# A mixture-of-experts transformer layer on one core: the lists of expert jobs built with merged comparisons, and one shared projection moved around the last router logits

## The chip, the cores and the metric

The kernel runs on one core of one Trainium2 chip. The metric is the device time in microseconds (us) from the start of the program to its end. Times inside the program come from one profiled execution; they count from the first instruction.

## The reference, cut to what matters

The layer takes `x` (2 sequences of 1,024 tokens of 256 values). It has two halves: linear attention with decay, and a feed-forward part with 16 experts, of which each token uses 4, plus one shared expert.

```python
h = _layernorm(x, axis=-1) * (1 + ca) + sa
x = x + ga * _L0_attn_ref(h, ...)                 # 16 heads of 16, chunks of 128 tokens
h = _layernorm(x, axis=-1) * (1 + cb) + sb
x = x + gb * _L0_ffn_ref(h, ...)

# in _L0_ffn_ref, x is h as 2048 rows of 256
router_logits = x @ gate_w.T                      # 16 logits a token
routing_probs = softmax(router_logits)
topk_w, topk_idx = top_k(routing_probs, 4)
topk_w = topk_w / topk_w.sum(axis=-1, keepdims=True)
shared = (silu(x @ Wg.T) * (x @ Wu.T)) @ shared_down.T    # inner width 704
shared = shared * sigmoid(x @ shared_gate_vec.T)
sparse = sum over experts e: (silu(x @ gate_e.T) * (x @ up_e.T)) @ down_e.T * weight of e   # inner width 176
return shared + sparse
```

## The kernel before, in words

The 2,048 tokens are 16 tiles of 128 (`NT` = 16). Everything is written out by hand: one instruction list for each engine, with semaphores between them. There is no planner; an engine does its list in order, and a wait holds all that is behind it on the same engine.

**Attention.** A loop over steps `s` from 0 to 23 treats tile after tile in a software pipeline. Each engine has its own list of stages in a step. The last stages belong to the router: for tile `s - 7` TensorE computes the logits (`router_logits`, L1357) from the transposed rows `h2T`, VectorE copies them (`copy_logits`, L938), and takes the top experts, their index and a one-hot mask (L944 to L972). In the last steps, when there are fewer tiles left, TensorE fills in the shared expert's first projection for tiles 0 to 3 (`hidden_fill`, L1375 and L1366); ACT applies the silu and a copy, GpSimd multiplies the two (`s_hid`, L701), in six blocks `m`. Five blocks have 128 rows, the last a tail of 64. On GpSimd blocks 4 and 5 come last, after the second norm of the last tile. `route_tables` (L977 to L979) makes constants on VectorE in step 7, just before `mask_scores` (L860).

**Between attention and jobs.** `count_tokens` (L1424 to L1429) sums the masks with 32 small bf16 matmuls: one with 256 columns, fifteen with 240 down to 16 columns (1,920 in sum), sixteen with 16. From the counts VectorE works out for each token and choice the slot in the list of its expert (L1030 to L1044): `slot_blk`, the number of the job (79 jobs, `NJ`), and `slot_row`, the row in it. Then the lists are turned around by matmuls. For each of 64 pairs of tile and choice, VectorE writes two one-hot operands: `row_hot` (128 x 128, L1050), which is `row_value` = 1 + p/128 of the token's partition p where the column is `slot_row`, and `blk_hot` (128 x 79, L1051), which is 2^(1+q) where the column is `slot_blk`, q being the pair's number. The product adds in PSUM, for every row and job, a number whose exponent and leading bits tell the pair and the partition. `place_tokens(t)` (L1435) does the four matmuls of tile t as soon as VectorE has written its eight operands (`hot_done`). After the last one VectorE decodes the sums to `token_of` and `choice_of` (L1055 to L1061).

TensorE's list in this stretch: `count_tokens`; `shared_out(0)`, the shared expert's second projection for tiles 0 to 3 (`shared_down`, L1442, five blocks a tile, and `shared_down_tail`, L1446); eight rounds of one half of `shared_hidden(1, ..)` and `place_tokens` of two tiles; the rest of `shared_hidden(1)`; `shared_out(1)`; then the jobs.

**Jobs.** 79 jobs, each 128 gathered rows through one expert, in a pipeline over TensorE, ACT, VectorE and GpSimd (gather and scatter by indirect DMA). The sums over choices, and the rest of the shared expert, follow.

Of the kernel before, what the change touches and what calls it, by code (L numbers as in the profile page):

```python
# [61 lines left out]
def build(nc, x, Wq, Wk, Wv, Wo, Wg1, Wg2, norm_w, c, wmod, router_w, expert_gu, expert_d, shared_gu, shared_d,  # L62
# [4 lines left out]
    with ExitStack() as ctx, ExitStack() as attention, ExitStack() as routing:  # L67
# [3 lines left out]
        def sem(name):  # L71
            return ctx.enter_context(nc.semaphore(name))
# [16 lines left out]
        token_id = sb("token_id", [P, 1])  # L89
        row_value = sb("row_value", [P, 1])  # L90
        before = sb("before", [P, P], BF16)
        ones = sb("ones", [P, P], BF16)
# [128 lines left out]
        slot_blk = rt("slot_blk", [P, NQ])  # L221
        slot_row = rt("slot_row", [P, NQ])
        row_hot = rt("row_hot", [P, NT, TOPK, P], BF16)
# [54 lines left out]
        hot_done, tokens_ready, tokens_done, experts_done = sem("hot_done"), sem("tokens_ready"), sem("tokens_done"), sem("experts_done")  # L278
        gates_done = sem("gates_done")
        s_gu_ready, s_silu_done, s_up_done, s_hid_done, s_y_ready, s_y_done = (sem("s_gu_ready"), sem("s_silu_done"), sem("s_up_done"), sem("s_hid_done"),  # L280
# [338 lines left out]
        def _(pool):  # L619
# [3 lines left out]
            pool.memset(ones[:, :], 1.0).then_inc(iota_done, 1)  # L623
            pool.memset(one_row[:, :], 1.0).then_inc(iota_done, 1)
            pool.memset(half_neg[:, :], -0.5).then_inc(zeros_set, 1)
            for b in range(B):
# [134 lines left out]
        def _(dve):  # L761
# [196 lines left out]
            def choice_onehot(k):  # L958
                if not live(k):
                    return  # L960
                dve.wait_ge(choice_done, k + 1)
                if k == 0:
                    dve.wait_ge(iota_done, 5)
                dve.tensor_tensor(onehot[:, row_tile(k), :, :], iota_f[:, 0:E].unsqueeze(1).to_broadcast([P, TOPK, E]),
                                  choice[:, row_tile(k), :].unsqueeze(2).to_broadcast([P, TOPK, E]), ALU.is_equal).then_inc(onehot_done, 1)
# [8 lines left out]
            def route_tables(k):  # L974
                if live(k, 0, 0):
                    dve.wait_ge(iota_done, 5)
                    dve.tensor_copy(iota_b[:, :], iota_f[:, :]).then_inc(before_done, 1)  # L977
                    dve.tensor_scalar(before[:, :], iota_f[:, :], token_id[:, 0:1], None, ALU.is_gt).then_inc(before_done, 1)
                    dve.tensor_scalar(row_value[:, :], token_id[:, :], 1.0 / P, 1.0, ALU.mult, ALU.add).then_inc(before_done, 1)  # L979

            for s in range(NT + 8):
# [63 lines left out]


            for t in range(NT):
                for k in range(TOPK):
                    q = t * TOPK + k
                    dve.tensor_scalar(row_hot[:, t, k, :], iota_b[:, :], slot_row[:, q:q + 1], row_value[:, 0:1], ALU.is_equal, ALU.mult)  # L1050
                    last = dve.tensor_scalar(blk_hot[:, t, k, :], iota_b[:, 0:NJ], slot_blk[:, q:q + 1], 2.0 ** (1 + q), ALU.is_equal, ALU.mult)  # L1051
                last.then_inc(hot_done, 1)
# [79 lines left out]
        def _(pe):  # L1132
# [246 lines left out]
            def hidden_fill(k, i):  # L1379
# [6 lines left out]
                shared_hidden(0, i // 2, [i % 2])  # L1386

            for s in range(NT + 8):
                project_vg(s - 2)
# [8 lines left out]
                modulate_rows(s - 2, 2)  # L1398
                modulate_rows(s - 2, 3)
                router_logits(s - 7)  # L1400
                hidden_fill(s - 3, 1)
                new_state(s - 3)
# [36 lines left out]

            def shared_down(q, t):  # L1440
                for m in range(SF):
                    pe.matmul(down_bank(q, t), s_hid[:, m, t * P:(t + 1) * P], ws_d[:, m, :], start=(m == 0), stop=False)  # L1442

            def shared_down_tail(q, t):
                rows = slice(ST * (t % 2), ST * (t % 2 + 1))
                pe.matmul(down_bank(q, t), s_hid[rows, SF, t // 2 * P:(t // 2 + 1) * P], ws_d[rows, SF, :],  # L1446
                          start=False, stop=True).then_inc(s_y_ready, 1)

            def shared_out(q):
                if q >= EARLY:  # L1450
                    pe.wait_ge(ye_done, NJ)
                pe.wait_ge(s_hid_done, (q + 1) * SM - 1)
                for t in range(2):
                    y_bank_free(q, t)
                    shared_down(q, t)
                pe.wait_ge(s_hid_done, (q + 1) * SM)
                for t in range(2):
                    shared_down_tail(q, t)
                for t in range(2, SHARED_T):
                    y_bank_free(q, t)  # L1460
                    shared_down(q, t)
                for t in range(2, SHARED_T):
                    shared_down_tail(q, t)

            def y_bank_free(q, t):
                if q < EARLY:
                    at_least(pe, s_y_done, q * SHARED_T + t - 1)
                elif q > EARLY:
                    pe.wait_ge(result_done, finished_count(q - 1, "o", t))
# [123 lines left out]
```

## Time and profile before

| | us |
|---|---|
| median of 3 runs | 535.25 (535.09 to 535.73) |
| the profiled execution's own time | 535.01 |
| its span, first to last instruction | 533.2 |
| TensorE busy with matmuls | 494.5 (93% of the span) |
| VectorE busy | 305.1 (57%) |
| GpSimd busy | 326.5 (61%) |
| ACT busy | 209.2 (39%) |
| mean granted TensorE clock | 0.981 |

How to read it: the table has means over three stages. The attention takes the time up to about 205 us, the stretch with the lists 205 to 258 us, the jobs and sums the rest. Between first and last instruction lie 533.2 us; 1.8 us more are around them.

### The profile page before, as it was taken

The numbers are of one execution on the slowest core, as the hardware profiler recorded it, in microseconds if no ns is written. First come the engines' busy times: TensorE is split into PE (matmuls) and PEld (weight loads), VectorE is DVE, ScalarE is ACT, GpSimd is POOL, SyncE is SP. The second block draws the span as 40 slices with busy tenths as digits, with TensorE's granted clock in tenths as the row PEclk, the third lists the DMA queues.
The fourth block names the chain that finished last, engine by engine and source line by source line (L and its number), as shares of the span: only waits on it lengthen the run. The fifth ranks groups of instructions, "written<-read, shape, count | busy, mean of one in ns | idle before, by whom it ended". The sixth has DMA issues, their size and how long they took to land.

```text
span 533.2 us, 9731 instructions
## 1 busy us (share of the span) xinstructions
PE 494.5 (93%) x2778; PEld 325.8 (61%) x2778; DVE 305.1 (57%) x882; ACT 209.2 (39%) x552; POOL 326.5 (61%) x342
## 2 busy tenths in 40 slices
PE   4998999999997987988999999999999999999936
PEld 3455666666665545645677777777777767546424
DVE  1489999998999346995122232222222222058996
ACT  2364665565654342243233333343343333330210
POOL 2336988787886562024477777777777777553350
PEclk9999999999999997999999999999999999999968
DMA  9991000000000005600233333233333333157451
GB/s 268 363 377 68 11 12 20 13 11 21 11 12 22 10 20 101 129 0 20 60 104 105 98 104 106 98 109 100 101 106 101 109 100 100 51 186 236 132 176 59
DMA packets 30070, 51.06 MB, mean 96 GB/s; under 512 B 6523, under 2 KB 21771, under 8 KB 29899
## 3 DMA queue, kind: packets, MB, share of 16 engines
q0 software_dynamic: 9888, 29.11, 17.4%
q1 hardware_dynamic: 18203, 18.73, 11.6%
q10 hardware_dynamic: 1936, 2.65, 1.6%
q8 instruction: 26, 0.43, 0.3%
q14 instruction: 17, 0.14, 0.1%
HBM read 35.93 MB, written 14.55 MB: 95 GB/s over the span
## 4 chain that ended last, share of the span: by engine, by line
PE 72%; DVE 14%; issue 5%; POOL 4%; DMA 3%; ACT 1%; SPq 0%; DVEq 0%; POOLq 0%
PE score_bank L1492 17%; PE score_bank L1375 8%; PE y_bank L1510 6%; PE o_bank L1510 6%; PE x_bank L1196 5%; PE v_bank L1210 4%; PE score_bank L1485 3%; DVE row_hot L1050 3%; PE o_bank L1265 2%; PE score_bank L1239 2%; PE y_bank L1326 2%; DVE blk_hot L1051 2%; PE o_bank L1442 2%; PE x_bank L1501 2%; PE v_bank L1501 1%
## 5 line engine op out<-in xcount | busy, mean ns | idle before, releaser
L1078 DVE TENSOR_TENSOR hid<-sg,score_bank 128x176 f32<-128x176 f32 x79 | 26.6, 337 | 154.2 <-ACT sg L592 154.2
L1492 PE MATMUL score_bank<-w_gu,xeT 128*128 x316 | 106.8, 460 | 0.7 <-ACT xeT L588 0.7
L734 POOL DMA_INDIRECT y_rows<-ys,choice_of x79 | 78.0, 987 | 30.0 <-issue 20.4
L729 POOL DMA_INDIRECT xg<-h_rows,token_of x79 | 76.8, 972 | 28.9 <-issue 23.2
L1375 PE MATMUL score_bank<-h2T,ws_gu 128*128 128x512 f32 x160 | 73.1, 598 | 1.7 <-issue 1.7
L1492 PEld LDWEIGHTS score_bank<-w_gu,xeT 128*128 128x128 f32 x316 | 53.8, 190 | 17.6 <-issue 0.9
L668 POOL TENSOR_TENSOR rms<-ss_eps,half_neg 128x16 f32<-128x16 f32 x16 | 46.6, 2910 | 20.4 <-DVE ss_eps L899 20.2
L701 POOL TENSOR_TENSOR s_hid<-s_silu,s_up 128x512 f32<-128x512 f32 (+1 forms) x24 | 28.5, 1195 | 42.2 <-ACT s_up L534 40.1
L1375 PEld LDWEIGHTS score_bank<-h2T,ws_gu 128*128 128x128 f32 x160 | 29.1, 190 | 31.4 <-issue 31.2
L592 ACT ACTIVATE sg<-score_bank 128x176 f32<-128x176 f32 x79 | 25.0, 317 | 57.9 <-PE score_bank L1492 57.9
L1510 PE MATMUL o_bank<-w_d,hidT 88*128 x160 | 41.2, 379 | 0.0
L1510 PE MATMUL y_bank<-w_d,hidT 88*128 x156 | 40.1, 379 | 0.0
L860 DVE TENSOR_TENSOR probs_all<-score_bank,decay_t 128x512 f32<-128x512 f32 x64 | 39.6, 680 | 0.0
L1196 PE MATMUL x_bank<-w_qk,hT 128*128 128x512 f32 x64 | 31.6, 618 | 0.6 <-ACT hT L433 0.6
L1485 PE MATMUL score_bank<-ident,xg 128*128 128x128 f32 x158 | 30.5, 275 | 0.6 <-DMA xg<-h_rows,token_of 0.5
L650 POOL TENSOR_TENSOR rope_b<-qk,rope_t 128x256 f32<-128x256 f32 x16 | 17.7, 1109 | 21.3 <-ACT qk L442 21.3
L588 ACT COPY xeT<-score_bank 128x256 f32<-128x256 f32 x79 | 29.6, 377 | 1.4 <-PE score_bank L1485 0.6
L1210 PE MATMUL v_bank<-w_vg,hT 128*128 128x512 f32 x64 | 30.1, 593 | 0.0
L1442 PE MATMUL o_bank<-ws_d,s_hid 128*128 128x256 f32 x60 | 18.6, 470 | 10.8 <-issue 8.8
L1510 PEld LDWEIGHTS o_bank<-w_d,hidT 88*128 88x128 f32 x160 | 27.2, 190 | 2.3
L1510 PEld LDWEIGHTS y_bank<-w_d,hidT 88*128 88x128 f32 x156 | 26.5, 190 | 2.1
L1485 PEld LDWEIGHTS score_bank<-ident,xg 128*128 128x128 f32 x158 | 21.6, 142 | 10.1 <-DMA xg<-h_rows,token_of 2.8
(191 smaller groups left out, 919.3 us busy)
## 6 DMA issues: line engine op xcount, KB each, us to landing
y<-y_rows POOLq DMA_DIRECT2D x16, 512.0 KB, 4.9
w_gu<-in_expert_gu SPq DMA_DIRECT2D x1, 5632.0 KB
w_d<-in_expert_d SPq DMA_DIRECT2D x1, 2816.0 KB
h_rows<-h SPq DMA_DIRECT2D x16, 128.0 KB, 1.7
out_rows<-result SPq DMA_DIRECT2D x16, 128.0 KB, 1.7
x_all<-in_x SPq DMA_DIRECT2D x2, 640.0 KB, 8.9
ws_gu<-in_shared_gu SPq DMA_DIRECT2D x2, 640.0 KB, 8.8
xg<-h_rows,token_of POOLq DMA_INDIRECT x79
```

The source lines that it names most:

```text
L588: act.copy(xeT[u % 2][:, :, :], bank[u % 2][:, 0:D].rearrange("p (k t) -> p k t", k=KC)).then_inc(xeT_done, 1)
L668: pool.tensor_tensor(rms[k % B][:, :], ss_eps[k % B][:, :], half_neg[:, :], ALU.pow).then_inc(rms_done, 1)
L729: pool.indirect_dma_start(xg[s % 4][:, :], None, h2_rows, bass.IndirectOffsetOnAxis(ap=token_of[:, s:s + 1], axis=0)).then_inc(gathered[s ...
L734: pool.indirect_dma_start(y_rows, bass.IndirectOffsetOnAxis(ap=choice_of[:, s:s + 1], axis=0), ys[s % 4][:, :], None).then_inc(y_stored[s ...
L860: dve.tensor_tensor(probs[k % B][:, g], score_bank[g][:, :, :], decay_t[:, g, :, :], ALU.mult).then_inc(probs_done, 1)
L1196: last = pe.matmul(x_bank[:, :], hT[k % B][:, c, :], w_qk[:, c, :], start=(c == 0), stop=(c == KC - 1))
L1210: last = pe.matmul(v_bank[:, :], hT[k % B][:, c, :], w_vg[:, c, :], start=(c == 0), stop=(c == KC - 1))
L1375: last = pe.matmul(bank[2 * (m % 2) + g], ws_gu[:, k, g, m * P:(m + 1) * P], h2T[:, k, q * 512:(q + 1) * 512], start=(k == 0), stop=(k == ...
L1442: pe.matmul(down_bank(q, t), s_hid[:, m, t * P:(t + 1) * P], ws_d[:, m, :], start=(m == 0), stop=False)
L1485: last = pe.transpose(bank[u % 2][:, k * P:(k + 1) * P], xg[u][:, k * P:(k + 1) * P], ident[:, :])
L1492: last = pe.matmul(bank[2 + (u + 1) % 2][:, 0:2 * I_E], xeT[(u + 1) % 2][:, k, :], w_gu_flat[:, bass.ds(e * (KC * 2 * I_E) + k * 2 * I_E, ...
L1510: last = pe.matmul(bank[6 + (u + 1) % 2][:, 0:D], hidT[(u + 1) % 2][:, h, :], w_d_flat[:, bass.ds(e * (2 * D) + h * D, D)], start=(h == 0) ...
```

## The change

Two parts.

*Operands of the lists.* `slot_row` becomes bf16. The four `row_hot` operands of a tile are written by one `tensor_tensor` comparison of 4 x 128 columns, without a value. The value moves to `blk_hot`, which is now multiplied by `hot_value[:, q]`, one number per partition and pair: 2^(1+q) * (1 + p/128). `hot_value` is made once: GpSimd writes the integers 128 + q, VectorE shifts them left by 23 bits (as bits of an f32 that is 2^(1+q)) and multiplies them by `row_value`; both are in `route_tables`.

*The first shared down projection.* The five blocks of `shared_down(0, 0)` leave `shared_out(0)`. `down_fill` does blocks 0 and 1 just before the last tile's `router_logits`, and blocks 2 to 4 just after it. It waits for five `s_hid` blocks and for what else uses `o_bank`. `count_tokens` follows, and `shared_out(0)` begins with tile 1's blocks.

```diff
+        power_bits = sb("power_bits", [P, NQ], I32)
+        hot_value = sb("hot_value", [P, NQ])
...
-        slot_row = rt("slot_row", [P, NQ])
+        slot_row = rt("slot_row", [P, NQ], BF16)
...
+            pool.iota(power_bits[:, :], [[1, NQ]], base=128, channel_multiplier=0).then_inc(iota_done, 1)
...
                     dve.tensor_scalar(row_value[:, :], token_id[:, :], 1.0 / P, 1.0, ALU.mult, ALU.add).then_inc(before_done, 1)
+                    dve.tensor_scalar(power_bits[:, :], power_bits[:, :], 23, None, ALU.logical_shift_left).then_inc(hot_steps, 1)
+                    dve.wait_ge(hot_steps, 1)
+                    dve.wait_ge(before_done, 3)
+                    dve.tensor_scalar(hot_value[:, :], power_bits[:, :].bitcast(F32), row_value[:, 0:1], None, ALU.mult).then_inc(hot_steps, 1)
...
+            dve.wait_ge(hot_steps, 2)
             for t in range(NT):
+                dve.tensor_tensor(row_hot[:, t, :, :], iota_b[:, :].unsqueeze(1).to_broadcast([P, TOPK, P]),
+                                  slot_row[:, t * TOPK:(t + 1) * TOPK].unsqueeze(2).to_broadcast([P, TOPK, P]), ALU.is_equal)
                 for k in range(TOPK):
                     q = t * TOPK + k
-                    dve.tensor_scalar(row_hot[:, t, k, :], iota_b[:, :], slot_row[:, q:q + 1], row_value[:, 0:1], ALU.is_equal, ALU.mult)
-                    last = dve.tensor_scalar(blk_hot[:, t, k, :], iota_b[:, 0:NJ], slot_blk[:, q:q + 1], 2.0 ** (1 + q), ALU.is_equal, ALU.mult)
+                    last = dve.tensor_scalar(blk_hot[:, t, k, :], iota_b[:, 0:NJ], slot_blk[:, q:q + 1], hot_value[:, q:q + 1], ALU.is_equal, ALU.mult)
                 last.then_inc(hot_done, 1)
...
+            def shared_down(q, t, blocks=range(SF)):
+                for m in blocks:
+                    pe.matmul(down_bank(q, t), s_hid[:, m, t * P:(t + 1) * P], ws_d[:, m, :], start=(m == 0), stop=False)
...
+            def down_fill(k, blocks):
+                if not live(k, LAST):
+                    return
+                pe.wait_ge(s_hid_done, SM - 1)
+                pe.wait_ge(o_copied, NT)
+                pe.wait_ge(qd_done, CARRIED)
+                pe.wait_ge(qkT_done, 2 * NT)
+                shared_down(0, 0, blocks)
...
+                down_fill(s - 7, (0, 1))
                 router_logits(s - 7)
+                down_fill(s - 7, (2, 3, 4))
...
                 for t in range(2):
-                    y_bank_free(q, t)
-                    shared_down(q, t)
+                    if (q, t) != (0, 0):
+                        y_bank_free(q, t)
+                        shared_down(q, t)
...
             def y_bank_free(q, t):
+                if (q, t) == (0, 1):
+                    pe.wait_ge(logits_done, NT)
```

## Rows read from the trace of the kernel before

**Rows 1.** Chain that ended last, 196 to 262 us: start us, us, what.
```profile
213.80 0.31 DVE row_hot L1050
...
214.27 0.22 DVE row_hot L1050
...
226.58 1.31 DVE row_hot L1050
...
240.93 0.05 issue
```

**Rows 2.** Timeline of TensorE, mixed stage: start us, us, what [idle before <-releaser].
```profile
221.70 1.99 PE L1375 MATMUL score_bank<-h2T,ws_gu 128*128 128x512 f32 x4
...
234.32 1.95 PE L1375 MATMUL score_bank<-h2T,ws_gu 128*128 128x512 f32 x4
...
240.97 0.33 PE L1435 MATMUL x_bank<-blk_hot,row_hot 128*128 128x79 bf16 x4 [0.72 <-DVE blk_hot L1051]
```

**Rows 3.** Timeline of GpSimd, 195 to 245 us.
```profile
202.71 1.94 POOL L701 TENSOR_TENSOR s_hid<-s_silu,s_up 128x512 f32<-128x512 f32 x2
226.57 1.26 POOL L701 TENSOR_TENSOR s_hid<-s_silu,s_up 128x512 f32<-128x512 f32 x1 [21.92 <-ACT s_up L534]
...
240.87 1.26 POOL L701 TENSOR_TENSOR s_hid<-s_silu,s_up 128x512 f32<-128x512 f32 x1 [4.63 <-ACT s_up L534]
```

**Rows 4.** Single lines of VectorE: duration ns least/median/most, first and last start us.
```profile
L1050 DVE TENSOR_SCALAR row_hot<-iota_b,slot_row,row_value x64: 299/303/1395, 213.8 to 240.5; 128x128 bf16<-128x128 bf16 x64
...
L1051 DVE TENSOR_SCALAR blk_hot<-iota_b,slot_blk x64: 229/235/1259, 214.0 to 240.7; 128x79 bf16<-128x79 bf16 x64
...
L964 DVE TENSOR_TENSOR onehot<-iota_f,choice x16: 213/722/750, 80.1 to 205.9; 128x64 bf16<-128x64 f32 x16
...
L812 DVE TENSOR_SCALAR mod_rows<-mod_rows x2: 285/285/285, 30.9 to 45.7; 128x256 f32<-128x256 f32 x2
...
L1104 DVE TENSOR_SCALAR xg<-y,weight x8: 346/350/1181, 472.0 to 519.4; 128x256 f32<-128x256 f32 x8
```

**Rows 5.** Timeline of TensorE, shared down projection of tiles 0 and 2.
```profile
208.70 4.45 PE L1442 MATMUL o_bank<-ws_d,s_hid 128*128 128x256 f32 x10
...
216.56 2.42 PE L1442 MATMUL o_bank<-ws_d,s_hid 128*128 128x256 f32 x10 [0.62 <-ACT acc L611]
```

**Rows 6.** Timelines of TensorE and VectorE around the last logits and counts.
```profile
201.80 0.53 PE L1357 MATMUL y_bank<-w_r,h2T 128*128 128x32 f32 x4
...
202.36 0.17 DVE L938 COPY logits<-y_bank 128x17 f32<-128x17 f32 x1 [1.48 <-PE y_bank L1357]
...
204.95 0.17 DVE L938 COPY logits<-y_bank 128x17 f32<-128x17 f32 x1
...
206.43 0.39 PE L1424 MATMUL v_bank<-mask,before 128*128 128x256 bf16 x1 [1.54 <-DVE mask L972]
...
208.88 0.17 DVE L1030 TENSOR_SCALAR count_i<-v_bank 128x16 int32<-128x16 f32 x1 [2.30 <-PE v_bank L1429]
```

**Rows 7.** Windows: stretch, us, busy (x) of PE, PEld, DVE, ACT, POOL, granted clock, DMA share, GB/s.
```profile
168.00:174.00 6.00, 3.39 (x28) 2.13 (x29) 5.23 (x19) 1.51 (x5) 3.65 (x3) 1.00 0.06 22
202.00:206.00 4.00, 1.34 (x9) 0.94 (x8) 3.33 (x13) 2.08 (x6) 2.62 (x3) 1.00 0.35 94
206.00:212.00 6.00, 5.57 (x40) 4.77 (x41) 3.42 (x12) 0.00 (x0) 0.00 (x0) 0.50 0.75 134
```

**Rows 8.** Timelines in the attention: step 7, and an early `rope_a` (L828).
```profile
39.02 2.90 POOL L668 TENSOR_TENSOR rms<-ss_eps,half_neg 128x16 f32<-128x16 f32 x1 [2.40 <-DVE ss_eps L899]
...
41.58 0.68 DVE L828 TENSOR_TENSOR rope_a<-qk,rope_t 128x512 f32<-128x512 f32 x1
...
75.30 3.01 POOL L668 TENSOR_TENSOR rms<-ss_eps,half_neg 128x16 f32<-128x16 f32 x1 [1.26 <-DVE ss_eps L899]
...
75.52 2.47 DVE L860 TENSOR_TENSOR probs_all<-score_bank,decay_t 128x512 f32<-128x512 f32 x4
...
79.96 0.32 PE L1265 MATMUL o_bank<-probs_all,v 128*32 128x128 f32 x4
```

More of the change, by code:

```diff
@@ L278, in build @@
         hot_done, tokens_ready, tokens_done, experts_done = sem("hot_done"), sem("tokens_ready"), sem("tokens_done"), sem("experts_done")
-        gates_done = sem("gates_done")
+        gates_done, hot_steps = sem("gates_done"), sem("hot_steps")
         s_gu_ready, s_silu_done, s_up_done, s_hid_done, s_y_ready, s_y_done = (sem("s_gu_ready"), sem("s_silu_done"), sem("s_up_done"), sem("s_hid_done"),
@@ L962, in choice_onehot @@
                 if k == 0:
-                    dve.wait_ge(iota_done, 5)
+                    dve.wait_ge(iota_done, 6)
                 dve.tensor_tensor(onehot[:, row_tile(k), :, :], iota_f[:, 0:E].unsqueeze(1).to_broadcast([P, TOPK, E]),
@@ L975, in route_tables @@
                 if live(k, 0, 0):
-                    dve.wait_ge(iota_done, 5)
+                    dve.wait_ge(iota_done, 6)
                     dve.tensor_copy(iota_b[:, :], iota_f[:, :]).then_inc(before_done, 1)
@@ L1386, in hidden_fill, with shared_down_tail @@
                 shared_hidden(0, i // 2, [i % 2])
+            def shared_down(q, t, blocks=range(SF)):
+                for m in blocks:
+                    pe.matmul(down_bank(q, t), s_hid[:, m, t * P:(t + 1) * P], ws_d[:, m, :], start=(m == 0), stop=False)
+            def shared_down_tail(q, t):
+                rows = slice(ST * (t % 2), ST * (t % 2 + 1))
+                pe.matmul(down_bank(q, t), s_hid[rows, SF, t // 2 * P:(t // 2 + 1) * P], ws_d[rows, SF, :],
+                          start=False, stop=True).then_inc(s_y_ready, 1)
+            def down_fill(k, blocks):
[6 more added lines that the diff above has]
+                shared_down(0, 0, blocks)
             for s in range(NT + 8):
@@ L1438, in place_tokens @@
                     last.then_inc(tokens_ready, 1)
[L1440 to L1447, printed above, removed]
             def shared_out(q):
```

## The prediction

> **What bounds the kernel now.** I read the page first, then the chain that ended last between 196 and 262 us, then the timelines of TensorE, VectorE and GpSimd in that stretch, then single lines for the price of each form. By the page TensorE is the bound in the mean. That share is no guide here: both edits sit in the 40 us between the attention and the expert jobs, and there the chain is another. It runs on VectorE for 27.13 us, from the first `row_hot` at 213.80 to the end of the last `blk_hot` at 240.93, and goes back to TensorE only then [rows 1]. TensorE starts the mixed stage (`shared_hidden(1)` with `place_tokens`) at 221.70 and waits for `blk_hot` near its end, 0.72 us for the last tile alone [rows 2]. So in this stage the list of jobs decides, and time that TensorE wins ahead of it becomes waiting, until VectorE is faster than TensorE's own pace. From 241.30 (0.33 us after 240.97) on TensorE goes through, so the time of the kernel follows the end of VectorE's loop one for one.
>
> How far could TensorE run ahead? It goes eight rounds of a hidden half and two tiles placed; from 221.70 to 234.32 are six in 12.62, 2.10 us each. Unheld from 221.70 they would end at about 238.8; they end at 241.30 [rows 2]. So 2.5 us is the most that a faster VectorE alone could give, and more only if TensorE starts earlier too.
>
> **The loop of hot rows.** From the pair at 214.27 to the one at 226.58 are 33 pairs in 12.31 us, 0.373 us a pair, 1.49 us a tile, 23.9 us for 16 tiles. The other 3.2 us are three stalls of 1.0 to 1.1 us, where an instruction takes up to 1.40 us instead of 0.30 while GpSimd runs an `s_hid` product. Three such products begin inside the loop, the first at 226.57; the fourth comes at 240.87, when the last `blk_hot` is already under way [rows 1, 3, 4].
>
> The edit replaces four `row_hot` by one `tensor_tensor` over 512 elements, and gives every `blk_hot` a second per-partition scalar. Prices:
> - Four `row_hot`: 0.303 long, and the next instruction starts some 0.08 before the end of one, so 4 x 0.2215 = 0.886 us a tile removed.
> - The comparison: no bf16 `tensor_tensor` of this size is in the trace. An f32 one of 512 (`rope_a`) lasts 0.68, and four in a row (`probs_all`) take 2.47, 0.60 each start to start [rows 8]: one element per cycle, one end. The other end is two per cycle, 0.267 us less, 0.33. A small one with the same kind of broadcast (`onehot`, 64 elements) lasts 0.213 at the least, the price of one element per cycle as well, though its inputs are f32 [rows 4]. I take 0.605.
> - `blk_hot`: a pointer scalar is not free. 256 f32 elements by an immediate take 0.285, by a pointer 0.350 [rows 4], so some 0.06 us. `row_hot` has the very form of the new `blk_hot`, with two pointers, and costs 0.2215 for 128 elements; 79 elements are 0.013 less if it handles four a cycle, thus 0.209. Adding 0.063 to today's 0.152 gives 0.2155. I take 0.209, the row of that form. Four cost 0.836, against 0.608 now.
>
> New tile: 0.605 + 0.836 = 1.44 us against 1.494, so the loop gains 16 x 0.053 = 0.85 us (0.43 with the higher price of `blk_hot`). Of the 0.28 us a tile that the merged comparison saves, 0.23 is paid back to the second pointer. The three stalls stay, since the same products still fall inside the loop.
>
> A rule on the comparison: the Trainium skill, "VectorE: DVE Perf Modes" (the perf-mode tier table), gives a bf16 `tensor_tensor` two elements per cycle, while "Vector Engine (DVE) Microarchitecture Reference" of the Trainium skill (5.1 Performance modes) tells of one element read 16 times as a source of a two-source instruction with 2-byte operands, which ran at one. `slot_row` is read in that way, each value 128 times. By the first the loop would gain 5.1 us, by the second 0.85; no row here decides it.
>
> **The split projection.** The new first condition is `s_hid` block 4. GpSimd's pair of products starts at 202.71, and its first, 1.26 long, ends at 203.97 [rows 3]. So TensorE begins blocks 0 and 1 at 204.02. Ten matmul records, five blocks, take 2.42 us at full clock [rows 5], of which some 0.16 is the last one's length beyond the next start: 0.226 a record, 0.90 for two blocks. Queued behind them are the last logits, which start at 204.93. VectorE copied logits 0.56 us after such a start (201.80 to 202.36), thus at 205.49; before, it did so at 204.95, held by its own queue [rows 6]. All that VectorE has behind it (top experts, index, choice, mask), and `count_tokens`, which waits for the masks, comes 0.54 us later: +0.54. Blocks 2 to 4 (1.36 us) run from 205.4 to 206.8, before the masks (206.97); they cost nothing. Were the masks ready earlier, the counts would be late by what sticks out.
>
> What it buys. TensorE was busy 1.34 of the 4 us from 202 to 206; then its granted clock fell to the lower of its two levels (1.2 GHz), 0.50 from 206 to 212 [rows 7]. With the blocks it is busy from 204.02 on without a gap, about 2.7 of these 4 us. A stretch of 3.39 in 6 us kept the full clock [rows 7], so I expect it to stay. Then the counts run at 2.4 GHz. They take 2.45 us from the first matmul (206.43) to VectorE's `count_i` (208.88) [rows 6], of which 256 + 1,920 columns at the lower level are 1.81 us and would be 0.91; the last sixteen matmuls of 16 columns may give 0.1 more. Gain on VectorE's path 0.91 to 1.01, taken 0.95.
>
> For TensorE itself, five blocks leave the stretch behind the counts, where they ran at the lower clock (4.45 us with the last one's length, 4.28 without) [rows 5]. The mixed stage would start near 221.70 + 0.54 - 0.95 - 4.28 = 217.0. By itself this is worth nothing: TensorE catches up with VectorE's tiles after some four rounds, at about 226 us, and follows them from there. Its wait in this stage grows from 2.5 to about 6 us.
>
> **The rest.** One `iota` more at the start of GpSimd's queue, before the first rows of `x` are there: nothing. Two small VectorE instructions and two waits join `route_tables`, ahead of `mask_scores` at 75.52; by my estimate 0.4 us together. The probabilities behind them are complete at 77.99 and first read by TensorE at 79.96 [rows 8]: nothing, with 0.4 as the other end. The wait for `hot_steps` ahead of the loop: 0.03. `slot_row` as bf16: nothing.
>
> **Sum**, against the profiled execution's 535.01: +0.54 - 0.95 + 0.03 - 0.85 = -1.23, so 533.8; the median of 535.25 goes to **534.0**.
>
> **Rivals.**
> - *The comparison takes two elements a cycle.* Tile 0.34 + 0.84 = 1.18; the loop ends at 235.4, 5.5 us earlier than now. TensorE, from 217.0 with eight rounds, would be done at about 234.2, so VectorE still just decides: 529.7. For it: all operands are 2 bytes wide. Against: the innermost step of 0. 12%.
> - *The clock falls all the same*, or the counts don't gain by it: +0.54 + 0.03 - 0.85 = -0.28, 535.0. Against: the busy shares above. 10%.
> - *A fourth stall.* The fourth `s_hid` product follows from the end of tile 13 (a hidden half, an ACT copy, then GpSimd) and starts 0.06 us ahead of the loop's end now; the last `blk_hot` has started 0.2 us before it. Two tiles take 2.99 us now and 2.88 then, so it still misses; with tiles of more than about 1.55 us one instruction would be caught, and 1.05 of stall leaves -0.2: 535.1. Here I also put a spill of the 0.4 us from the attention. 12%.
> - *Slower: the new shift waits for GpSimd.* At 75.30 GpSimd begins `rms`, 3.01 us long [rows 8]. If the shift of `power_bits` (one source, 64 elements) is shut out until 78.31, as products shut `row_hot` out, `mask_scores` of that step ends at about 80.9, TensorE is held by 0.9 us, and VectorE carries 2.5 us into the next steps. Up to 2.5 us in all: 536.5. It decides from a wait of some 1.5 us on. Against it: `rope_a` at 41.58 started inside such an `rms` (39.02 to 41.92) and took its usual 0.68 [rows 8]; but that one has two sources. 8%. The Trainium skill, "SBUF — State Buffer" (SBUF: two separate sides), states an exclusive lock that a GpSimd instruction holds for its whole length; the row of `rope_a` speaks against that for `rms`.
>
> **Chances.** The forecast as summed has 58%, with its own range 532.1 to 534.9 (a second pointer at half its price makes the loop 1.9 us shorter; the higher price and 0.4 from the attention leave -0.4). The range 532.1 to 535.7 takes in the clock and the fourth stall with some spill, and leaves out the first and the last rival, 20%. What a measurement of this kernel can tell from no change is 0.2%, 1.07 us. The forecast lies just beyond it: of its 58% I put 36 on faster, 22 on the same. Faster 0.36 + 0.12 = 0.48; same 0.22 + 0.10 + 0.10 = 0.42; slower 0.08 + 0.02 = 0.10.
>
> **What would show it.** `row_hot` x16 at 0.69 us (0.42: first rival); `blk_hot` at 0.29 instead of 0.235; a tile at 1.44; the last logits copied 0.5 us later after their transposes; granted clock 1.00 from 206 on; `count_i` 1.5 us behind the first count; the loop from 213.4 to 239.7 with three stalls; the idle time in front of `place_tokens` up to about 6 us. The prediction is wrong if the pointer costs nothing, if the comparison runs at another rate, or if the attention's steps grow longer.

## The result, and the profile after

The changed kernel takes 539.05 us (median of 8 runs, 536.82 to 541.26), the kernel before on the same chip 535.70 (8 runs, 535.05 to 537.76): a ratio of 1.0059, 95% interval 1.0036 to 1.0083. It is slower by 3.4 us, and both the 534.0 that I forecast and the upper end of my range, 535.7, are missed. The profiled execution took 539.09 us, with a span of 536.9 (before: 533.2).

Since every instruction has its time in the trace, the difference can be cut up at marks that both kernels have. All durations in us:

| from, to | before | after | difference |
|---|---|---|---|
| start, first scores on TensorE | 29.5 | 29.9 | +0.4 |
| scores of step 7, scores of step 8 (other steps are equal to 0.03) | 9.71 | 11.18 | **+1.47** |
| last scores, last logits on TensorE | 35.02 | 37.77 | **+2.75** |
| last logits, `count_i` | 4.60 | 3.63 | -0.97 |
| `count_i`, first `row_hot` | 4.92 | 4.91 | 0 |
| the loop of hot rows | 27.12 | 26.05 | -1.07 |
| end of the loop, first job on TensorE | 16.89 | 16.90 | 0 |
| first job, end of the span | 275.4 | 276.45 | +1.05 |

The first and the last line are not the change's: over the twelve kernels of this study the first scores start between 29.1 and 30.5, and the stretch from the first job to the end varies between 275.1 and 276.5, in no relation to the edits that I can see. What is left is a gain of 2.04 behind the last logits and a loss of 4.22 ahead of them. Of that loss 0.7 was forecast (the blocks ahead of the logits); for the other 3.5 I had written "nothing".

**Where I had looked.** The split projection on TensorE and what VectorE makes of the logits and the counts; against [rows 5, 6]:

```profile
207.98 1.13 PE L1399 MATMUL o_bank<-ws_d,s_hid 128*128 128x256 f32 x4 [0.78 <-POOL s_hid L704]
208.94 0.53 PE L1366 MATMUL y_bank<-w_r,h2T 128*128 128x32 f32 x4
209.31 1.54 PE L1399 MATMUL o_bank<-ws_d,s_hid 128*128 128x256 f32 x6
211.00 0.28 PE L1453 MATMUL v_bank<-mask,before 128*128 128x256 bf16 x1
...
221.19 1.99 PE L1384 MATMUL score_bank<-h2T,ws_gu 128*128 128x512 f32 x4
...
243.59 0.33 PE L1464 MATMUL x_bank<-blk_hot,row_hot 128*128 128x79 bf16 x4 [0.62 <-DVE blk_hot L1060]
```

```profile
209.51 0.18 DVE L941 COPY logits<-y_bank 128x17 f32<-128x17 f32 x1 [0.53 <-PE y_bank L1366]
...
212.57 0.17 DVE L1037 TENSOR_SCALAR count_i<-v_bank 128x16 int32<-128x16 f32 x1 [1.41 <-PE v_bank L1458]
```

The logits wait behind two blocks and are copied 0.57 after their start. From the first count (211.00) to `count_i` it is 1.57 instead of 2.45, since the clock is full now: windows of after, with the columns of [rows 7].

```profile
172.00:176.00 4.00, 1.44 (x13) 0.70 (x6) 3.49 (x11) 1.14 (x4) 2.90 (x1) 1.00 0.03 6
176.00:178.00 2.00, 2.00 (x4) 0.86 (x3) 0.42 (x2) 0.00 (x0) 0.00 (x0) 0.63 0.00 0
178.00:180.00 2.00, 2.00 (x5) 1.01 (x3) 0.00 (x0) 1.08 (x2) 0.27 (x1) 0.51 0.00 0
...
206.00:212.00 6.00, 4.59 (x36) 3.63 (x36) 3.97 (x16) 2.04 (x6) 2.61 (x3) 1.00 0.50 110
```

The two lines of the loop (least/median/most ns), against [rows 4], and GpSimd's products, against [rows 3]:

```profile
L1056 DVE TENSOR_TENSOR row_hot<-iota_b,slot_row x16: 675/682/691, 217.5 to 242.0; 128x512 bf16<-128x512 bf16 x16
...
L1060 DVE TENSOR_SCALAR blk_hot<-iota_b,slot_blk,hot_value x64: 291/297/1250, 218.1 to 243.2; 128x79 bf16<-128x79 bf16 x64
```

```profile
226.06 1.90 POOL L704 TENSOR_TENSOR s_hid<-s_silu,s_up 128x512 f32<-128x512 f32 x1 [17.45 <-ACT s_up L536]
...
243.58 1.26 POOL L704 TENSOR_TENSOR s_hid<-s_silu,s_up 128x512 f32<-128x512 f32 x1 [5.05 <-ACT s_up L536]
```

A product that runs alone takes 1.26; those in the loop take longer and hold one `blk_hot` each, up to 1.25. The fourth comes at 243.58, after the loop's end at 243.53: three stalls, as before.

**Where I had not looked.** Step 7 on VectorE, first of before, then of after:

```profile
75.52 2.47 DVE L860 TENSOR_TENSOR probs_all<-score_bank,decay_t 128x512 f32<-128x512 f32 x4
...
78.39 0.60 DVE L879 SCALAR_TENSOR_TENSOR state<-state,decay_s_t,state_new 128x128 f32<-128x128 f32 x2
78.91 0.69 DVE L956 CAST choice<-top_i 128x4 f32<-128x4 uint32 x1
...
80.11 0.21 DVE L964 TENSOR_TENSOR onehot<-iota_f,choice 128x64 bf16<-128x64 f32 x1
...
80.54 0.41 DVE L916 TENSOR_TENSOR x_all<-y_bank,x_all 128x256 f32<-128x256 f32 x1
```

```profile
75.97 0.18 DVE L983 TENSOR_SCALAR power_bits<-power_bits 128x64 int32<-128x64 int32 x1
76.19 0.25 DVE L986 TENSOR_SCALAR hot_value<-power_bits,row_value 128x64 f32<-128x64 f32 x1
76.36 2.48 DVE L863 TENSOR_TENSOR probs_all<-score_bank,decay_t 128x512 f32<-128x512 f32 x4
...
79.23 1.49 DVE L882 SCALAR_TENSOR_TENSOR state<-state,decay_s_t,state_new 128x128 f32<-128x128 f32 x2
80.64 0.69 DVE L959 CAST choice<-top_i 128x4 f32<-128x4 uint32 x1
...
81.84 0.75 DVE L967 TENSOR_TENSOR onehot<-iota_f,choice 128x64 bf16<-128x64 f32 x1
...
82.80 0.41 DVE L919 TENSOR_TENSOR x_all<-y_bank,x_all 128x256 f32<-128x256 f32 x1
```

And GpSimd's products over the same stretch, before and after:

```profile
78.67 0.90 POOL L650 TENSOR_TENSOR rope_b<-qk,rope_t 128x256 f32<-128x256 f32 x1 [0.36 <-ACT qk L442]
79.53 1.38 POOL L652 TENSOR_TENSOR rope_b<-qk,rope_t 128x256 f32<-128x256 f32 x1
```

```profile
79.12 0.72 POOL L653 TENSOR_TENSOR rope_b<-qk,rope_t 128x256 f32<-128x256 f32 x1 [0.36 <-ACT qk L444]
79.80 0.77 POOL L655 TENSOR_TENSOR rope_b<-qk,rope_t 128x256 f32<-128x256 f32 x1
```

Read the durations, not the idle times: neither VectorE nor GpSimd shows a wait for the other here. Before, VectorE begins the two state updates 0.28 ahead of GpSimd's first product; they take 0.60, and it is GpSimd that is stretched (0.90 and 1.38). After, the two new instructions put VectorE 0.40 later against its step (the sum that I had estimated), so the product begins 0.11 ahead of the state update. Now GpSimd runs at its own 0.72 and 0.77, and VectorE is stretched: 1.49 for the state update (+0.89), 0.75 for `onehot` (+0.54). (`choice`, of 4 elements, is stretched in both kernels: 0.69, where it takes 0.16 in step 11 of the kernel before.) With the first 0.40 that makes `x_all` 1.8 later in its step. TensorE's router logits wait for it; before, then after:

```profile
81.75 0.63 PE L1357 MATMUL y_bank<-w_r,h2T 128*128 128x32 f32 x4
```

```profile
83.36 0.60 PE L1366 MATMUL y_bank<-w_r,h2T 128*128 128x32 f32 x4 [1.10 <-DVE x_all L919]
```

Before, they start 0.80 behind the end of `x_all` (80.95), with no wait; after, 0.15 behind it. So 0.65 us of the delay were spare time, and 1.17 reach TensorE. Behind the logits its next transposes (`oP`) start 1.48 after them instead of 1.21, and the scores are 1.47 late. So 0.40 us of work cost 1.47 us of the step.

The second loss is just behind the last scores: TensorE before, then after.

```profile
173.39 1.96 PE L1375 MATMUL score_bank<-h2T,ws_gu 128*128 128x512 f32 x4 [1.65 <-issue]
175.18 1.03 PE L1326 MATMUL y_bank<-w_og,oT 128*128 128x256 f32 x4
```

```profile
175.65 2.88 PE L1384 MATMUL score_bank<-h2T,ws_gu 128*128 128x512 f32 x4 [2.00 <-issue]
178.32 1.83 PE L1335 MATMUL y_bank<-w_og,oT 128*128 128x256 f32 x4
```

TensorE idles 0.35 longer ahead of the first `hidden_fill` (2.00 for 1.65), and then its clock falls to the lower level for 3.4 us (granted clock 0.63 and 0.51 in the two windows above; before it was 1.00 in both). The matmuls take 0.92 and 0.80 longer. Of the 2.75 in the table, 0.35 are the idle time and 0.71 the blocks ahead of the logits (so much they take in experiment 3, which has them and no fall of the clock); the other 1.69 are the clock.

### The profile page after: what moved, and what is told of

It is laid out like the page before. It is cut to its first block, busy times and chain, and to the rows that moved or that the text cites. A ratio compares the mean times of both kernels' runs of the same rounds, so it can differ in the third digit from the quotient of the medians.

```text
span 536.9 us, 9693 instructions
## 1 busy us (share of the span) xinstructions
PE 496.2 (92%) x2778; PEld 324.9 (61%) x2778; DVE 304.7 (57%) x836; ACT 209.3 (39%) x552; POOL 327.3 (61%) x343
## 4 chain that ended last, share of the span: by engine, by line
PE 41%; POOL 23%; issue 17%; DVE 15%; DMA 3%; ACT 1%; SPq 0%; POOLq 0%; DVEq 0%
POOL y_rows L737 9%; POOL xg L732 9%; PE score_bank L1384 7%; PE x_bank L1205 4%; PE v_bank L1219 3%; DVE blk_hot L1060 3%; PE score_bank L1515 3%; PE o_bank L1274 2%; PE y_bank L1335 2%; PE score_bank L1248 2%; PE o_bank L1399 2%; DVE row_hot L1056 2%; DVE probs_all L863 1%; PE y_bank L1399 1%; PE y_bank L1366 1%
## 5 line engine op out<-in xcount | busy, mean ns | idle before, releaser
L704 POOL TENSOR_TENSOR s_hid<-s_silu,s_up 128x512 f32<-128x512 f32 (+1 forms) x24 | 29.8, 1248 | 39.9 <-ACT s_up L536 37.9
L524 ACT ACTIVATE s_silu<-score_bank 128x512 f32<-128x512 f32 x20 | 11.9, 597 | 41.9 <-PE score_bank L1384 33.3
L1399 PE MATMUL o_bank<-ws_d,s_hid 128*128 128x256 f32 x60 | 16.9, 433 | 11.8 <-issue 8.9
```

What stands on the lines that cost most here:

```text
L704: pool.tensor_tensor(s_hid[:, m, 0:n], s_silu[m % 2][:, 0:n], s_up[m % 2][:, 0:n], ALU.mult).then_inc(s_hid_done, 1)
```

## The experiments

They come in three groups (1 to 4, 5 to 8, 9 and 10), each on its own chip and with runs of the kernel before on the same chip, by which its ratios are formed. The medians of the kernel before are 537.16, 536.61 and 535.82 in them, so between groups only ratios should be compared. The ratios are the recorded ones of all runs; they aren't quotients of the medians, and differ from those by up to 0.002.

**1. The constants made later.** The changed kernel, with its two constants computed where VectorE waits for the counts anyway:

```diff
 (route_tables)
-                    dve.tensor_scalar(power_bits[:, :], power_bits[:, :], 23, None, ALU.logical_shift_left).then_inc(hot_steps, 1)
...
-                    dve.tensor_scalar(hot_value[:, :], power_bits[:, :].bitcast(F32), row_value[:, 0:1], None, ALU.mult).then_inc(hot_steps, 1)
 (behind shared_gate)
+            dve.tensor_scalar(power_bits[:, :], power_bits[:, :], 23, None, ALU.logical_shift_left).then_inc(hot_steps, 1)
...
+            dve.tensor_scalar(hot_value[:, :], power_bits[:, :].bitcast(F32), row_value[:, 0:1], None, ALU.mult).then_inc(hot_steps, 1)
             dve.wait_ge(counts_ready, 1)
```

> The changed kernel with its two constant instructions taken out of step 7 and put where VectorE waits for the counts. Theory (step 7 pushes the state update into the GpSimd product, and the phase shift then lets the clock fall at the end of the attention): step 7 to 8 is back at 9.71 us, the logits of the last tile come about 3.5 us earlier than in the changed kernel, the loop still takes 26.1 us, and the time is the kernel before less 1.2 us, 534.0 to 534.8. Rival (the split projection is what costs): no gain, 538 to 539. Rival (merged operands cost): also 538 to 539.

Measured: 536.09 us (12 runs, 534.86 to 537.37), ratio 0.9987 (0.9969 to 1.0004); the kernel before had 537.16 in this group. Step 7 is back at 9.71, the idle time at 1.65, the count takes 1.57 and the loop 26.06. The clock still fell at 174 us in the profiled execution, so the last logits come 1.9 us earlier than in the changed kernel and not 3.5, and my idea that the delay of step 7 makes the clock fall is out. The intervals of the two ratios don't overlap: the constants in the attention made the change slower. What the rest of it gives is -0.7 us by the ratio, with an interval of -1.7 to +0.2 that takes in nothing; I had expected -1.2.

**2. The constants alone.** The kernel before, with `power_bits` and `hot_value` made in `route_tables` and read by nothing.

> The kernel before with nothing but the iota and the two constant instructions in step 7, whose result nobody reads. Theory: TensorE's step 7 to 8 takes some 11.2 us instead of 9.71, state in that step takes 1.5 us instead of 0.6, and the kernel is slower by 1.5 us, by 3.5 us where the clock falls at the end of the attention as well: 537 to 539. Rival (split or operands cost): the same as before, 535.2 to 535.8.

Measured: 539.16 (11 runs, 538.11 to 541.85), ratio 1.0053 (1.0032 to 1.0074). Step 7 takes 11.19, the state update 1.49, `onehot` 0.75, and the idle time is 2.01; the clock fell at 175 us. Two instructions whose result nobody reads bring everything that was lost in the attention.

**3. The split alone.** The kernel before, with `down_fill`, `shared_out` and `y_bank_free` as changed.

> The kernel before with only the first down projection split around the last logits. Theory: logits 0.5 us later, counts at full clock 0.95 us faster, so VectorE's loop starts 0.4 us earlier and the kernel is 0.4 us faster, 535.3 beside 535.7. Rival (the split costs): 537 or more.

Measured: 536.76 (12 runs, 535.29 to 538.20), ratio 0.9999 (0.9981 to 1.0017). Windows of this kernel:

```profile
202.00:206.00 4.00, 2.71 (x16) 2.23 (x16) 2.94 (x11) 2.02 (x6) 2.59 (x3) 1.00 0.40 100
206.00:212.00 6.00, 5.27 (x50) 3.86 (x49) 4.25 (x15) 0.50 (x2) 0.00 (x0) 1.00 0.73 134
```

TensorE is busy 2.71 of 4 us (I had said about 2.7) and the clock stays at 1.00. The counts start 0.62 later against the last scores and take 1.57, 0.88 less: 0.26 us to the good on the path, where I had 0.4. That is below what a median of runs shows here.

**4. The operands alone.** The changed kernel without the split, constants late as in 1.

> The kernel before with only the merged comparison and the value in blk_hot, constants made where VectorE waits for the counts. Theory: the loop takes 26.1 us instead of 27.1, counts still at the lower clock, 1.0 us faster than before, 534.7. Rival (merged operands cost): 537 or more.

Measured: 537.02 (12 runs, 534.94 to 538.03), ratio 0.9993 (0.9975 to 1.0012). The 1.0 us that I expected don't stand clear of the noise. The loop takes 26.16, the count 2.45 as before. The clock fell at 174 us here too, in a kernel that has neither the constants in the attention nor the split, and by the time of the counts again (granted clock 0.75 from 206 to 212).

**5. The constants behind the state update.** I took the state update, which the delay pushes behind GpSimd's product, for the place of the loss, and tried the kernel before with the constants in step 8 right behind it:

```diff
                 update_state(s - 4)
+                hot_constants(s - 8)
                 statistics(s - 5, 2, [6, 7])
```

> The kernel before with the iota and the two constant instructions (unread), not in step 7 ahead of mask_scores but in step 8 right behind the state update. Theory (the cost is the state update pushed into GpSimd's rope product): state takes 0.60 us again, step 7 is back at 9.71, and what is left of the cost is under 0.5 us in step 8; time within 0.5 us of the kernel before of the same call. Rival (0.4 us more on VectorE anywhere in the attention costs 1.5 us, because VectorE is full): 1.5 us slower, as the run with the constants alone.

Measured: 538.97 (6 runs, 538.50 to 539.30), ratio 1.0046 (1.0028 to 1.0064). The expectation fell: the step takes 11.29, no less. VectorE shows why.

```profile
78.71 0.60 DVE L882 SCALAR_TENSOR_TENSOR state<-state,decay_s_t,state_new 128x128 f32<-128x128 f32 x2
79.23 0.74 DVE L979 TENSOR_SCALAR power_bits<-power_bits 128x64 int32<-128x64 int32 x1
80.01 0.65 DVE L982 TENSOR_SCALAR hot_value<-power_bits,row_value 128x64 f32<-128x64 f32 x1
```

The state update is quick again, but now the constants themselves take 0.74 and 0.65, where they took 0.18 and 0.25 in the changed kernel, and `onehot` is held as there (0.74). So it isn't one instruction that is at fault. Four products of GpSimd stand in a row from 79 to 82.5 us, and four short instructions of VectorE that begin inside one (the two constants, `choice`, `onehot`) are stretched by 0.40 to 0.58 us each, while `rope_a`, which begins 0.13 ahead of one, takes its 0.68. What is added here begins inside a product itself.

**6. One constant.** The kernel before with the shift alone in `route_tables` (`hot_value` isn't made).

> The kernel before with the iota and only the first of the two instructions, the shift of 64 integers, in step 7. It delays VectorE by 0.1 us. Theory of the collision: in the trace of before the second half of the state update starts some 0.02 us ahead of GpSimd's product (78.65 beside 78.67), so even 0.1 us throws it behind: state 1.3 to 1.5 us in step 8, step 7 of 10.9 to 11.2, time 1.2 to 1.5 us over before. Rival (cost in proportion to the added work): step 7 at 9.8 to 10.1, time 0.1 to 0.4 us over.

Measured: 536.47 (12 runs, 535.26 to 537.78), ratio 1.0002 (0.9988 to 1.0016). The step takes 10.46, +0.75, between the numbers of both theories. The state update takes 1.07, `onehot` 0.74:

```profile
78.35 1.07 DVE L882 SCALAR_TENSOR_TENSOR state<-state,decay_s_t,state_new 128x128 f32<-128x128 f32 x2
...
80.54 0.74 DVE L967 TENSOR_TENSOR onehot<-iota_f,choice 128x64 bf16<-128x64 f32 x1
```

`probs_all` is 0.11 later in its step, and the advance of the state update on the first product is 0.18 instead of 0.28. That quarter of the delay brings half the loss: of the state update's two instructions the second is caught, which starts at 78.61, 0.09 behind the product (a stretch of 0.47 for 0.89), then `onehot`. `x_all` is 1.11 later, 0.65 of it spare. The later idle time is 1.65 here, so one instruction doesn't bring that part.

**7. The block operand merged instead.** From 1, with the roles changed: `row_hot` keeps its four `tensor_scalar`, which have two pointers anyway, and takes `hot_value` as the second; the four `blk_hot` of 79 columns become one comparison of 316. `slot_blk` is now bf16, `slot_row` f32 again.

```diff
             for t in range(NT):
-                dve.tensor_tensor(row_hot[:, t, :, :], iota_b[:, :].unsqueeze(1).to_broadcast([P, TOPK, P]),
...
                 for k in range(TOPK):
                     q = t * TOPK + k
-                    last = dve.tensor_scalar(blk_hot[:, t, k, :], iota_b[:, 0:NJ], slot_blk[:, q:q + 1], hot_value[:, q:q + 1], ALU.is_equal, ALU.mult)
+                    dve.tensor_scalar(row_hot[:, t, k, :], iota_b[:, :], slot_row[:, q:q + 1], hot_value[:, q:q + 1], ALU.is_equal, ALU.mult)
+                last = dve.tensor_tensor(blk_hot[:, t, :, :], iota_b[:, 0:NJ].unsqueeze(1).to_broadcast([P, TOPK, NJ]),
+                                         slot_blk[:, t * TOPK:(t + 1) * TOPK].unsqueeze(2).to_broadcast([P, TOPK, NJ]), ALU.is_equal)
```

> The changed kernel with constants late and the parts of the operands exchanged: row_hot keeps its four instructions with two pointers and takes hot_value as the second, blk_hot becomes one comparison of 4 x 79. Price of a pointer 0.06, of the comparison one element per cycle: tile 4 x 0.2215 + 0.40 = 1.29 us against 1.43 in the changed kernel; loop 23.7 us, 2.4 us less than with constants late (26.06), place_tokens 2.4 us earlier, time 2.4 us below the run with constants late: 533.7. Rival (TensorE's own pace becomes the bound first): gain under 1 us.

Measured: 533.41 (6 runs, 532.56 to 534.42), ratio 0.9947 (0.9926 to 0.9968), the kernel before at 536.61. It is faster than the kernel before, clear of the noise, while the changed kernel was slower (1.0059).

```profile
L1058 DVE TENSOR_SCALAR row_hot<-iota_b,slot_row,hot_value x64: 299/304/1304, 215.0 to 238.0; 128x128 bf16<-128x128 bf16 x64
...
L1059 DVE TENSOR_TENSOR blk_hot<-iota_b,slot_blk x16: 471/476/479, 215.9 to 238.2; 128x316 bf16<-128x316 bf16 x16
```

A tile is 1.29 from start to start (1.44 in the changed kernel), the loop 23.64, as expected.

**8. The same without the split.**

> The same exchanged operands, constants late, but the first down projection whole behind the counts as before. VectorE's loop 23.7 us, but it starts 0.35 us later than with the split, and TensorE begins its eight rounds at about 221.7 instead of 217: it would be done at 238.8 at the earliest, VectorE at 237.5. So here TensorE's pace is the bound: 1.2 us slower than with the split. Rival (the split is worth its 0.35 us alone): 0.3 to 0.4 us slower.

Measured: 534.75 (8 runs, 532.21 to 535.22), ratio 0.9952 (0.9931 to 0.9974). I had expected 1.2 us more than in 7. The times don't separate the two (their lowest runs are 532.21 here and 532.56 in 7), the two traces do. TensorE and VectorE of this kernel at the end of the loop:

```profile
240.55 0.47 PE L1462 MATMUL x_bank<-blk_hot,row_hot 128*128 128x79 bf16 x8
```

```profile
239.40 0.47 DVE L1059 TENSOR_TENSOR blk_hot<-iota_b,slot_blk 128x316 bf16<-128x316 bf16 x1
241.05 0.24 DVE L1064 COPY slot_val<-x_bank 128x79 f32<-128x79 f32 x1 [1.18 <-PE x_bank L1462]
```

VectorE is done at 239.87 and waits for TensorE: the last placement ends 71.06 us behind the last scores, against 69.73 in 7. With a loop this short TensorE's own pace decides in this execution, and only then are the five blocks that left its queue worth something on their own. One trace each shows it.

**9. The constants in step 0**, ahead of all steps, in the kernel before (`row_value` too).

> The kernel before with the iota and the constant instructions (unread) in step 0, where VectorE is idle for 6 us; row_value is made there too. Theory (only VectorE's lateness beside GpSimd's products costs): step 7 keeps 9.71 and the time is that of before within 0.2%. The wait of 2.00 us in front of the first hidden fill, which both kernels with the pair of constants in the attention have beside 1.65 in the others, tells what it hangs on: 2.00 here too if it follows the place in VectorE's instruction stream, 1.65 if it follows what happened in step 7. Rival (the instructions cost wherever they are): 1.5 us or more over before.

Measured: 537.03 (12 runs, 534.57 to 538.70), ratio 1.0022 (1.0002 to 1.0041), the kernel before at 535.82. Step 7 and those behind it are as in the kernel before (9.71 or 9.72), the loss of 1.47 is gone. But the idle time is 2.00, with the constants 160 us away from it, and in the profiled execution the clock was at its lower level for 6.8 us from there on (3.4 in the other kernels where it fell). Timelines of VectorE and of TensorE:

```profile
171.14 2.48 DVE L863 TENSOR_TENSOR probs_all<-score_bank,decay_t 128x512 f32<-128x512 f32 x4 [0.26 <-issue]
```

```profile
173.72 3.75 PE L1387 MATMUL score_bank<-h2T,ws_gu 128*128 128x512 f32 x4 [2.00 <-issue]
```

**10. The constants in step 10**, at the same place in the step as in the change, in the kernel before.

> The kernel before with the iota and the two constant instructions (unread) in step 10 ahead of mask_scores, where route_tables is not. Theory (a threshold: route_tables has used up the slack of step 7 already, and 0.4 us alone fit before GpSimd's products): step 10 of at most 10.0 us, time within 0.5 us of before. Rival (any step loses 1.5 us to 0.4 us of work): step 10 of 11.2 us, 1.5 to 2 us over before.

Measured: 535.53 (12 runs, 534.43 to 538.51), ratio 1.0005 (0.9982 to 1.0027). Step 10 takes 9.72 and the state update 0.60: the same two instructions in front of the same four cost nothing there. The rows tell why. VectorE and GpSimd there, first of the kernel before, then of this one:

```profile
107.15 0.60 DVE L879 SCALAR_TENSOR_TENSOR state<-state,decay_s_t,state_new 128x128 f32<-128x128 f32 x2
107.67 0.16 DVE L956 CAST choice<-top_i 128x4 f32<-128x4 uint32 x1
...
108.38 0.75 DVE L964 TENSOR_TENSOR onehot<-iota_f,choice 128x64 bf16<-128x64 f32 x1
...
107.82 1.23 POOL L650 TENSOR_TENSOR rope_b<-qk,rope_t 128x256 f32<-128x256 f32 x1 [0.47 <-ACT qk L442]
```

```profile
107.27 0.60 DVE L882 SCALAR_TENSOR_TENSOR state<-state,decay_s_t,state_new 128x128 f32<-128x128 f32 x2
107.79 0.71 DVE L959 CAST choice<-top_i 128x4 f32<-128x4 uint32 x1
...
109.02 0.21 DVE L967 TENSOR_TENSOR onehot<-iota_f,choice 128x64 bf16<-128x64 f32 x1
...
107.55 0.93 POOL L653 TENSOR_TENSOR rope_b<-qk,rope_t 128x256 f32<-128x256 f32 x1 [0.47 <-ACT qk L444]
```

The advance of the state update on the product was 0.67 and is now 0.28, what it was in step 8 of the kernel before: `route_tables` in step 7 had used up the rest. The stretch only passes from `onehot` to `choice`, and `x_all` is 0.36 later in its step, where TensorE has about 1.0 us to spare (its logits start 1.13 behind the end of `x_all`, 0.15 where they wait). So it is a threshold. The idle time is 2.00, and the clock did not fall at 173 us.

## Why the prediction failed

- **The last logits later (+0.54), the counts at full clock (-0.95).** Right in mechanism and nearly in size: +0.61 for the copy of the logits, and -0.88. The logits were copied 0.57 behind their start, the clock stayed at 1.00 from 206 to 212 us, and the rival of a clock that falls at the counts is out. The 0.1 that I gave the last sixteen matmuls wasn't there.
- **The loop (-0.85).** Right: -1.07. A tile takes the 1.44 of the sum; the 0.2 beyond it are the three stalls, 0.95 each instead of 1.0 to 1.1. The comparison takes 0.682 for 512 elements and 0.476 for the 316 of experiment 7, so 1.05 ns an element, the end that I had called one per cycle, and the second pointer makes `blk_hot` 0.062 longer (0.297 for 0.235). The rival of two elements a cycle is out. Of the two pages of the Trainium skill that I had weighed, "Vector Engine (DVE) Microarchitecture Reference" (5.1 Performance modes) agrees with this row; the tier table of "VectorE: DVE Perf Modes" doesn't hold for this pattern, whose innermost step is 0 in one source.
- **No fourth stall.** Right, by 0.05 us.
- **TensorE ahead of VectorE.** Right. The mixed stage lasts from 221.19 to 243.92, 22.7 us, against the 17.1 that I reckoned for it unheld, so it is held for 5.6 (4.6 of it stand as waits for `blk_hot` in TensorE's rows); I had said about 6. That it starts 4.2 later than my 217.0 is in the main the loss ahead of it: the last logits start at 208.94, and I had put them at 204.93.
- **The rest (nothing, with 0.4 as the other end): the step that failed.** I priced the two constants' own time, 0.4, rightly, and then looked only at who reads `probs_all` next, TensorE at 79.96 with two microseconds to spare [rows 8]. I didn't look at who stands behind `probs_all` in VectorE's own queue. There the state update had only 0.28 us of advance on GpSimd's products, and TensorE only 0.65 to spare behind `x_all`. Measured in place of "nothing", or of the 0.4 of the other end: +1.47 in the step (1, 2, 5, 6, 9 and 10 together show that it is these instructions at this place), and +0.35 of idle time at 173 us (2, 9 and 10). A fall of the clock there, another 1.69 in the profiled execution, stood in no term and no rival either; my rival of the clock was about the counts.
- **The slower rival** had the right instructions and the wrong mechanism. The shift starts at 75.97, 0.23 into GpSimd's `rms`, and takes its 0.18; `hot_value` runs in the same `rms`. A lock for the whole length, as "SBUF — State Buffer" of the Trainium skill (SBUF: two separate sides) states it, does not show for `rms`. Beside `rope_b` and `s_hid` one-source and two-source instructions of VectorE are stretched, and there the rows fit such a lock: the first half of the changed kernel's state update begins at 79.23, 0.11 behind the product, and ends at 79.99, 0.15 behind the product's end. Its 2.5 us and 8% were for another event; that the loss came out near them is luck.

The sum with what was measured: 0.71 - 0.97 - 1.07 + 1.47 + 0.35 = +0.49 us, with no fall of the clock at 176 us. So even without it the change would have gained nothing. The fall puts 1.69 on top in the profiled execution (and the first and last line of the table, which aren't the change's, another 1.45). It costs 1.4 to 1.8 us, by the stretch from the last scores to the last logits in pairs of kernels that differ in little else (37.34 in 1 and 37.16 in 7 against 35.74 in 3; 37.08 in 2 and 37.17 in 5 against 35.38 in 10, with the same idle time), and 2.9 in 9, where it lasted 6.8 us (38.30). Each low stretch of 3.4 us takes some 0.003 from a run's mean clock, and by that the runs of these two kernels can be sorted: those of kernel 1 at 0.988 have a median of 535.06 (6 runs), those at 0.985 537.02 (5 runs; one more is at 0.987). The changed kernel was at 0.988 in one run of eight (536.82), at 0.985 in five (median 539.01), at 0.982 in two. At equal clock it stands 1.76 and 1.99 above kernel 1, which fits 1.47 + 0.35 = 1.82; the rest of the difference between their medians, about 1, would then be that it had the slower clock more often. This is argued, not shown: the two ran on different chips, and the mean clock doesn't sort the kernel before (in the group of 1 its runs at 0.984 go from 534.76 to 538.23).

**What stays open.** Whether the longer idle time makes the fall likelier. It was in the profiled execution of four of the seven kernels with 1.65 us idle (1, 4, 7, 8; not in before, 3 and 6), and in four of the five with 2.00 (after, 2, 5, 9; not in 10). That doesn't tell. One profile a kernel shows the place of the fall, and the clock of the unprofiled runs only its sum.

Also open is what makes VectorE sit 0.26 us, for nothing that the trace shows, ahead of `probs_all` at 171 to 173 us. It is there in all five kernels that have both instructions somewhere ahead of it, even 160 us ahead (9), and in none of the seven others, the one with a single instruction (6) among them. That points at the place in VectorE's stream of instructions, not at time. I didn't shift the stream by other means to test it.

## What to carry to other kernels

Price an inserted instruction by its own engine's queue as well as by the reader of what it delays: follow the queue to the next instruction that runs beside GpSimd and to the one that another engine waits for, and look which side has how much advance, and how much the other engine has to spare. Where a value can be ready any time, put it where its engine waits anyway (experiment 1), or in a step with more advance (10: 0.67 us, where step 7 left 0.28). And when merging small instructions, merge those that lose the least by it: a `tensor_scalar` that has two pointers already took the value for nothing, and the short operand was the one to compare at 1.05 ns an element (7: 1.29 a tile against 1.44).

## What the chip showed that I had not expected

- Where an instruction of VectorE meets one of GpSimd's products, the one that starts later was stretched, in the state updates and constants looked at here: an advance of 0.28 left VectorE unhurt (0.60) and GpSimd stretched (0.90 and 1.38), a delay of 0.11 left GpSimd unhurt (0.72 and 0.77) and VectorE with 1.49. One instruction of 0.18 cost the step 0.75, two of 0.40 together 1.47. It isn't a full rule: `onehot` at 80.11 in the kernel before begins inside the second product and takes its 0.21; that product was itself still held then, beside `rope_a` (1.38 instead of 0.77).
- The same pair cost nothing three steps later (10), where the advance was 0.67: a stretch passed from `onehot` (0.75 to 0.21) to `choice` (0.16 to 0.71), and TensorE had time to spare.
- Two instructions early in the stream give VectorE an idle time of 0.26 us at another place of it, 160 us later, on every kernel that has them.
- The kernel before, too, has runs from 534.76 to 538.28 on one chip, and an edit that is worth 0.3 us (3) can only be read in the trace.
